# Outer stages of a graph network: scalar-vector products formed in two steps

### What is the reference?

```python
u0 = einsum('nu,nv,uvw->nw',    xs, a0, Wu_ss) * c + einsum('nui,nvi,uvw->nw', xv, a1, Wu_vv) * c_
u1 = einsum('nu,nvi,uvw->nwi',  xs, a1, Wu_sv) * c1 \
   + einsum('nui,nv,uvw->nwi',  xv, a0, Wu_vs) * c1
```

### What was edited?

The scalar-vector paths (sv: x scalar times a vector; vs: x vector times a scalar) are computed in another order. Before, all pairs x_u a_v were formed on VectorE and contracted with the weights on TensorE. After, TensorE first contracts the weights with the scalar factor (`mix`: for sv over u of xs, for vs over v of a0), which gives for each node a 32 x 32 matrix spread as 128 x 8 rows; VectorE multiplies it by the repeated vector factor for each of the three components, and TensorE sums over the remaining index with matrices of zeros and ones (`sum_v`, `sum_u`). For sv VectorE reads the matrix from PSUM; for vs ScalarE first copies it to SBUF (`mixT`). The sums have one set of PSUM banks instead of two, the freed pair holds `mix_ps`, `odd` is double-buffered at six chunks, and some tiles move into unused parts of `acc` and `base`. In blocks 4 to 9 `odd` now comes before `even`. The weights of sv and vs are loaded raw in stage e0 and reordered there by ScalarE.

```diff
+            sv = [(2 * k + vb, net.sum_v[:, b, :], (k, (3 * vb + k) % 4)) for vb in range(2) for k in range(3)]
+            plan += [("even", ss), ("odd", sv)]
...
+            vs = [(2 * wb + uu, net.sum_u[:, wb, :], (k, 2 * wb + uu)) for wb in range(2) for uu in range(2)]
+            plan += [("odd", vv), ("even", vs)]
...
-        odd = net.sb(f"{tag}_odd", [P, 12, GN], F32, c)
+        odd = net.sb(f"{tag}_odd", [P, 2, 6, GN], F32, c)
...
-        us_ps = [net.ps(f"{tag}_us_ps{s}", [P, 512], c) for s in range(2)]
-        uv_ps = [net.ps(f"{tag}_uv_ps{s}", [P, 2, GN], c) for s in range(2)]
+        us_ps, uv_ps = net.ps(f"{tag}_us_ps", [P, 512], c), net.ps(f"{tag}_uv_ps", [P, 2, GN], c)
+        mix_ps = [net.ps(f"{tag}_mix_ps{s}", [P, 2, GN], c) for s in range(2)]
...
-                    if has(j, u, -2):
-                        pe.wait_ge(usum_ready, g - 1)
+                    if has(j, u, -1):
+                        pe.wait_ge(usum_ready, g)
...
+            def mix(j, u, r):
+                g = 2 * j + u
+                if r == 0:
+                    pe.wait_ge(opsT_ready, g + 1)
+                if r == 4:
+                    pe.wait_ge(a_ready, g + 1)
+                if r < 2 and has(j, u, -1):
+                    pe.wait_ge(mixT_ready, 4 * g)
+                elif r >= 6:
+                    pe.wait_ge(mixT_ready, 4 * g + r - 5)
+                elif r >= 2:
+                    pe.wait_ge(prod_ready, NP_ * g + done(r - 2, "odd"))
+                x = xa[0:S0, u, 0 if r < 4 else 1, :]
+                for h in range(2):
+                    last = mm(mix_ps[r % 2][:, h, :], lay["mixed"][0 if r < 4 else 2][:, r % 4, h, :], x)
+                last.then_inc(mix_done, 1)
...
                 for b in range(NXB):
+                    if b < 4:
+                        mix(j, u, b + 2)
+                    elif b == 4:
+                        mix(j, u, 6)
+                        mix(j, u, 7)
+                    elif b >= 8 and coming:
+                        mix(*after, b - 8)
                     sum_up(j, u, b)
...
+            def keep_mix(j, u, m):
+                g = 2 * j + u
+                if has(j, u, -1):
+                    act.wait_ge(prod_ready, NP_ * g)
+                act.wait_ge(mix_done, NR * g + 4 + m + 1)
+                copy(mixT[:, 2 * m:2 * m + 2, :], mix_ps[m % 2][:, :, :]).then_inc(mixT_ready, 1)
...
                 if has(j, u, 1):
                     front(*at(j, u, 1))
+                keep_mix(j, u, 0)
+                keep_mix(j, u, 1)
                 if has(j, u, -1):
                     deviation(*at(j, u, -1))
+                keep_mix(j, u, 2)
+                keep_mix(j, u, 3)
+                if has(j, u, -1):
                     prepare(*at(j, u, -1))
...
+                    if kind == "odd" and b < 4:
+                        dve.wait_ge(mix_done, NR * g + b + 1)
+                        to = odd[:, b % 2, 0:6, :].rearrange("p (k v) n -> p k v n", v=2)
+                        one = mix_ps[b % 2][:, :, :].unsqueeze(1).broadcast_to([P, 3, 2, GN])
+                        two = ar[:, 4:10, :].rearrange("p (k v) n -> p k v n", v=2)
+                    elif kind == "even" and b >= 4:
+                        h = (b - 4) % 2
+                        dve.wait_ge(mixT_ready, 4 * g + 2 * h + 2)
+                        to = even[:, b % 2, 0:4, :].rearrange("p (w i) n -> p w i n", i=2)
+                        one = mixT[:, 4 * h:4 * h + 4, :].rearrange("p (i w) n -> p i w n", w=2)
```

More of the change, by code:

```diff
@@ L101, in constants @@
     net.gather_k = net.sb("gather_k", [P, 3, VD])
+    net.sum_v = net.sb("sum_v", [P, 4, V0])
+    net.sum_u = net.sb("sum_u", [P, 2, V0])
     with net.stage() as c:
@@ L105, in constants @@
         pad_i = net.sb("pad_i", [P, ER], I32, c)
+        split_i = net.sb("split_i", [P, 2], I32, c)
+        split_f = net.sb("split_f", [P, 2], F32, c)
         no_key = net.sb("no_key", [P, ER], I32, c)
@@ L110, in constants @@
         ident_made = net.sem("ident_made", c)
+        split_made = net.sem("split_made", c)
         pad_zero = net.sem("pad_zero", c)
@@ L134, in _ @@
             dve.tensor_copy(net.ramp[:, :], ramp_i[:, :])
-            dve.tensor_copy(net.part[:, :], part_i[:, :]).then_inc(floats_made, 1)
+            dve.tensor_copy(net.part[:, :], part_i[:, :])
+            dve.tensor_scalar(split_i[:, 0:1], part_i[:, :], int(math.log2(VP)), None, ALU.logical_shift_right)
+            dve.tensor_scalar(split_i[:, 1:2], part_i[:, :], VP - 1, None, ALU.bitwise_and).then_inc(split_made, 1)
+            dve.wait_ge(split_made, 1)
+            dve.tensor_copy(split_f[:, :], split_i[:, :]).then_inc(floats_made, 1)
             dve.wait_ge(floats_made, 1)
@@ L143, in _ @@
                 dve.tensor_copy(net.merge[half, :], net.ident[half, half])
+            for wb in range(4):
+                dve.tensor_scalar(net.sum_v[:, wb, :], net.ramp[:, 0:V0], float(-UP * wb), split_f[:, 0:1],
+                                  ALU.add, ALU.is_equal)
+            for wb in range(2):
+                dve.tensor_scalar(net.sum_u[:, wb, :], net.ramp[:, 0:V0], float(-VP * wb), split_f[:, 1:2],
+                                  ALU.add, ALU.is_equal)
             for h in range(3):
@@ L767, in collect_stage @@
         agg_ps = [net.ps(f"{tag}_agg_ps{s}", [P, 512], c) for s in range(2)]
+        mixed = [lay["mixed"] for lay in layers if "mixed" in lay]
+        raw = [[net.sb(f"{tag}_raw{n}{m}", [S0, V0, V0], F32, c) for m in range(2)] for n in range(len(mixed))]
         acc_zero = net.sem(f"{tag}_acc_zero", c)
@@ L817, in _ @@
                     n += 1
+            for (_, sv, _, vs, _), (raw_sv, raw_vs) in zip(mixed, raw):
+                act.dma_start(raw_sv[:, :, :], sv).then_inc(weights_loaded, 16)
+                act.dma_start(raw_vs[:, :, :], vs.rearrange("u v w -> v u w")).then_inc(weights_loaded, 16)
+                n += 2
             act.wait_ge(weights_loaded, 16 * n)
+            for (to_sv, _, to_vs, _, factor), (raw_sv, raw_vs) in zip(mixed, raw):
+                for vb in range(2):
+                    act.activation(to_sv[:, :, vb, :].rearrange("p a (w v) -> p a w v", v=VP),
+                                   raw_sv[:, vb * VP:(vb + 1) * VP, :].rearrange("p v (a w) -> p a w v", w=UP),
+                                   ACT.Copy, scale=factor)
+                for wb in range(2):
+                    act.activation(to_vs[:, :, wb, :].rearrange("p a (u w) -> p a u w", w=VP),
+                                   raw_vs[:, :, wb * VP:(wb + 1) * VP].rearrange("p (a u) w -> p a u w", u=UP),
+                                   ACT.Copy, scale=factor)
             for lay in layers:
@@ L1203, in _, with outer_schedule @@
             steps(pe, body)
-def outer_schedule(lay):
+def outer_schedule(net, lay):
     w = {k: v[0] for k, v in lay["chunks"].items()}
@@ L1215, in outer_schedule, with outer_stage, done @@
         if b < 4:
-            first = [(2 * v + uu, w["ss"][:, 2 * b + uu, v, :], "ab"[uu]) for v in range(4) for uu in range(2)]
-            second = [(4 * k + 2 * vi + uu, w["sv"][:, 2 * b + uu, vi, :], (k, (6 * vi + 3 * uu + k) % 4))
-                      for vi in range(2) for uu in range(2) for k in range(3)]
+            ss = [(2 * v + uu, w["ss"][:, 2 * b + uu, v, :], "ab"[uu]) for v in range(4) for uu in range(2)]
+            sv = [(2 * k + vb, net.sum_v[:, b, :], (k, (3 * vb + k) % 4)) for vb in range(2) for k in range(3)]
+            plan += [("even", ss), ("odd", sv)]
         else:
             k, ub = (b - 4) // 2, 2 * ((b - 4) % 2)
-            first = [(2 * v + uu, w["vs"][:, ub + uu, v, :], (k, (2 * v + uu) % 4)) for v in range(4) for uu in range(2)]
-            second = [(2 * vi + uu, w["vv"][:, ub + uu, vi, :], "ab"[uu]) for vi in range(2) for uu in range(2)]
-        plan += [first, second]
+            vv = [(2 * vi + uu, w["vv"][:, ub + uu, vi, :], "ab"[uu]) for vi in range(2) for uu in range(2)]
+            vs = [(2 * wb + uu, net.sum_u[:, wb, :], (k, 2 * wb + uu)) for wb in range(2) for uu in range(2)]
+            plan += [("odd", vv), ("even", vs)]
     return plan
-def outer_stage(net, tag, nxt, lay, prep, acc, C, table, made=False):
+def outer_stage(net, tag, nxt, lay, prep, acc, C, table, spare, y, made=False):
     nc = net.nc
-    plan = outer_schedule(lay)
+    plan = outer_schedule(net, lay)
     NP_ = len(plan)
     NXS = NXB // 2
+    NR = 8
+    def done(b, kind):
+        return next(n for n in (2 * b, 2 * b + 1) if plan[n][0] == kind) + 1
     with net.stage() as c:
@@ L1238, in outer_stage @@
         xnew = net.sb(f"{tag}_xnew", [P, 2, GT, D], F32, c)
-        usum = net.sb(f"{tag}_usum", [P, 4, GN], F32, c)
         xa = net.sb(f"{tag}_xa", [P, 2, 3, GN], F32, c)
@@ L1243, in outer_stage @@
         even = net.sb(f"{tag}_even", [P, 2, 8, GN], F32, c)
-        odd = net.sb(f"{tag}_odd", [P, 12, GN], F32, c)
-        y = net.sb(f"{tag}_y", [P, GT, D], F32, c)
```

(75 more changed lines are left out.)

### Where does the old version spend its time?

How to read it: one execution, slowest core, us unless ns; L and a number is a source line. 1 busy time by engine, 2 the same in 40 slices (tenths; PEclk the granted TensorE clock), 3 DMA queues, 4 the chain that set the end, 5 groups by cost and what they waited for, 6 DMA issues and landing times. The chain is left out here.

```text
span 7026.9 us, 110156 instructions
## 1 busy us (share of the span) xinstructions
PE 5144.0 (73%) x24940; PEld 3068.8 (44%) x24941; DVE 5244.9 (75%) x11149; ACT 1892.7 (27%) x6590; POOL 3588.4 (51%) x3482
## 2 busy tenths in 40 slices
PE   5177767679788788888877777777688756666666
PEld 4033333278344355555555555555344423333334
DVE  9677777667799889999844555554699978778874
ACT  2122222200011133333322222222111134444433
POOL 0177777700000077777724777777000077777771
PEclk9988888889898899999977998998899988888886
DMA  2344544488322233333342333335433223223234
GB/s 65 92 142 135 139 136 134 127 270 276 102 94 100 70 84 87 87 87 87 85 53 62 77 76 76 77 76 70 93 101 106 88 76 77 75 77 78 77 73 60
DMA packets 687284, 693.46 MB, mean 99 GB/s; under 512 B 350501, under 2 KB 597011, under 8 KB 687023
## 3 DMA queue, kind: packets, MB, share of 16 engines
q0 software_dynamic: 166656, 344.94, 19.6%
q1 hardware_dynamic: 427094, 286.00, 14.1%
q10 hardware_dynamic: 93414, 61.10, 3.8%
HBM read 555.46 MB, written 113.95 MB: 95 GB/s over the span
## 5 line engine op out<-in xcount | busy, mean ns | idle before, releaser
L967 POOL DMA_INDIRECT e_rows<-table,e_far x2640 | 2741.7, 1039 | 2737.9 <-ACT e_far L978 1939.4
L1198 PE MATMUL e_agg_ps<-e_msg,e_hot 128*128 128x385 f32 (+1 forms) x3520 | 1441.5, 559 | 569.0 <-DVE e_msg L1107 485.8
L1198 PEld LDWEIGHTS e_agg_ps<-e_msg,e_hot 128*128 128x128 f32 x3520 | 719.0, 215 | 1196.4 <-issue 912.3
L750 POOL DMA_INDIRECT made<-sp_made,sp_place x832 | 845.1, 1016 | 566.9 <-DVE sp_made L721 319.7
L610 PE MATMUL sp_row_ps<-tab,sp_hotT 128*128 x1664 | 777.2, 622 | 339.9 <-DVE sp_hotT L693 339.8
L1192 PE MATMUL e_agg_ps<-e_msg,e_hot 128*128 128x288 f32 x1760 | 670.1, 466 | 183.7 <-DVE e_msg L1087 183.4
L610 PEld LDWEIGHTS sp_row_ps<-tab,sp_hotT 128*128 128x128 f32 x1664 | 350.1, 219 | 766.4 <-issue 766.4
L1644 DVE TENSOR_TENSOR n_even<-n_xrep,n_arep 128x2048 f32<-128x2048 f32 x260 | 593.9, 2284 | 57.7 <-DMA n_xrep<-n_flat 57.7
L1644 DVE TENSOR_TENSOR n_odd<-n_xrep,n_arep 128x3072 f32<-128x3072 f32 (+1 forms) x260 | 538.9, 2073 | 80.7 <-PE n_us_ps L1377 80.3
L1092 DVE TENSOR_TENSOR e_prod<-e_rows,e_recs 128x384 f32<-128x384 f32 x660 | 401.7, 664 | 225.1 <-DMA e_rows<-table,e_far 224.8
L1187 PE MATMUL e_agg_ps<-e_rows,e_hot 128*128 128x160 f32 x1760 | 441.6, 336 | 148.6 <-DMA e_rows<-table,e_far 132.2
(11 more groups left out here) (320 smaller groups left out, 7588.0 us busy)
## 6 DMA issues: line engine op xcount, KB each, us to landing
e_recs<-made SPq DMA_DIRECT2D x220, 400.0 KB
n_xrep<-n_flat SPq DMA_DIRECT2D x520, 128.0 KB
sp_keyb<-dst_row ACTq DMA_DIRECT2D x416, 128.0 KB
e_rows<-table,e_far POOLq DMA_INDIRECT x2640
n_arep<-n_flat SPq DMA_DIRECT2D x260, 128.0 KB
e_recs<-rec_dst SPq DMA_DIRECT2D x440, 46.0 KB
made<-sp_made,sp_place POOLq DMA_INDIRECT x832
sp_recs<-rec_dst SPq DMA_DIRECT2D x416, 23.0 KB
```

The source lines that it names most:

```text
L750: pool.indirect_dma_start(made, bass.IndirectOffsetOnAxis(ap=place[:, u, q:q + 1], axis=0), to[:, u % SO, q, :], None).then_inc(stored[u % ...
L967: pool.indirect_dma_start(rows[:, u, q, :], None, table[0:NT * P, :], bass.IndirectOffsetOnAxis(ap=far[:, u, q:q + 1], axis=0))\
L1198: last = pe.matmul(agg_ps[m][:, 0:C], hot[:, m, q, :], msg[:, m, q, 0:C], start=(q == 0), stop=(q == JB - 1))
```

### How fast was the old version?

| what | value |
|---|---|
| median of 3 runs | 6999.56 us (6980.34 to 7006.38) |
| the profiled execution's own time | 7028.66 us |
| its span | 7026.9 us |
| VectorE (DVE) busy over the span | 75% |
| TensorE (PE) busy | 73% |
| ScalarE (ACT) busy | 27% |
| GpSimd (POOL) busy | 51% |
| stage n0, by its products | about 1,810 to 2,430 us |
| stage n2, by its products | about 4,980 to 5,620 us |

### What was predicted before the run?

VectorE was taken to bound both outer stages before, TensorE after: about 41 to 42 us a group plus a partly hidden stall and a little for the ring, 42.5 us; 6.1 us times 26 is 159 us, so 6840 us (6720 to 6930).

### What happened to the run time?

The edit saved 1.5% of the run time.

The kernel after takes 6885.7 us (median of 4 runs, 6872.12 to 6900.29) against 6995.05 us before on the same chip: a ratio of 0.9845, 95% interval 0.9823 to 0.9866, or 109 us less. The span of the profiled execution fell from 7026.9 to 6886.0 us; that pair differs by more than the medians, so I go by the two outer stages themselves. (A misprint in the diff above: `mixT` is rearranged "p (i w) n -> p w i n".)

The account below looks back on a forecast made before the run.

Parts of the forecast that it names:

- VectorE's work: Outer stages, products of a group of 256 nodes: 43.6 us before, 30.8 us after, so VectorE sheds 12.8 us a group.
- VectorE bound before, TensorE after: Both outer stages: VectorE, 90% busy or more, binds before; TensorE is expected to bind after, at about 41 to 42 us.
- The forecast's own terms: TensorE in a group: busy 39 to 42 us before, plus 7.8, minus 5.9, put at about 41 to 42 us.
- The price of the contractions: TensorE, each group: 16 full-width products gained, 0.49 us for each of two passes, plus 7.8 us.
- The saving on narrow matmuls: TensorE, each group: 48 narrow products lost, 0.12 us for each quarter-width one, four abreast, minus 5.9 us.
- The new ring TensorE, ScalarE, VectorE in mid-group adds a little: Mid-group in the outer stages: passing results from TensorE over ScalarE to VectorE adds a little; no size of its own given.
- The forecast of 42.5 us: Period of a group in the outer stages after the change: 42.5 us, 6.1 us less, times 26 is 159 us.
- The stall on the single set of sum banks: Each group's end: the next group waits for ScalarE's two copies of 0.6 us, partly hidden behind the first contractions.
- The rival: Outer stages: TensorE and VectorE wait in turn, period 52 us, kernel 7090 us; slower was given 0.05.
- the period before, read as 48.6 us: Group period in the outer stages before the change: 48.6 us, from 20.6 products of 2048 elements in 100 us.

### Why was the prediction right in direction and half too large in size?

6840 us was forecast, a gain of 159 us; 6885.7 us was measured, a gain of 109 us, within the range of 6720 to 6930.

The main cause: the change takes 12.5 us of busy time a group off VectorE, which had bound the two outer stages, and TensorE becomes the bound; besides, the contractions now go from TensorE, partly by way of ScalarE, to VectorE and come back as products, and this ring of waits holds TensorE up. So a group of 256 nodes falls only from 48.35 to 44.18 us. With the waits between TensorE, ScalarE and VectorE cut and all matmuls kept, TensorE was busy for 99% of the stages and a group took 40.7 us; with half of the scalar-scalar matmuls left out instead, the kernel gained 66.3 us, and with half of VectorE's scalar-scalar products left out only 21.5 us. 26 groups at 4.17 us are 108.3 us, which the stage lengths show.

- VectorE's work: forecast 30.8 us of products a group, measured 30.8 us. Reading one operand from PSUM cost nothing: 1536 elements took 1.75 us.
- VectorE bound before, TensorE after: right. TensorE was put at 41 to 42 us a group for its own work; with the ring cut it takes 40.7 us. That this came out so well is in part luck. The forecast's own terms, 39 to 42 us busy before the change, plus 7.8 for the contractions, minus 5.9 for the narrow matmuls saved, make 41 to 44 us; the two changes measured 8.4 and about 4.3 us (the next two points), so 4.1 us were added where 1.9 had been put. Against that, the 39.5 us that TensorE was busy in a group before were spent at a granted clock of 0.91 and 0.95, the 40.7 us at 0.99.
- The price of the contractions: 16 full-width matmuls were put at 7.8 us, and two of them occupy 1.05 us in the timeline (2139.15 to 2140.20), 8.4 us for all. Leaving them out, with the ring already cut, took the kernel from 6803.7 to 6713.8 us.
- The saving on narrow matmuls was forecast in proportion to their number, 5.9 us a group. It was about 4.3 us, four blocks with 0.44 us and six with 0.43 us less. For the scalar-vector sums the forecast was too much: 24 instructions occupied 1.43 us before and 12 occupy 0.99 us now. The likely cause, argued and not tried: the outputs lie in four quarters of 32 partitions, and six matmuls fall on them as 2, 2, 1, 1, so the fullest quarter still takes two in a row where it took three. For the vector-scalar sums, which went from two in each quarter to one, the time nearly halved (16 instructions in 1.00 us, 8 in 0.57 us); and 6 instructions of the linear term, one matmul in each of three quarters, took 0.56 us (2140.78 to 2141.34). The Trainium skill's page "TensorEngine Tiling (Array Packing)", "Key Properties", has the tiles of the array work independently; these rows agree with it, and with a burst that lasts as long as its fullest quarter.
- **The step that failed: "The new ring TensorE, ScalarE, VectorE in mid-group adds a little".** The forecast of 42.5 us had 0.5 to 1.5 us a group for this and for the single set of sum banks. The ring costs 3.4 us a group by the traces and 3.2 us by the medians: with its waits and ScalarE's copies cut, both stages fell from 1148.8 to 1059.3 us and the kernel to 6803.7 us. At its core are two waits of TensorE in each group of ten blocks: 1.2 us ahead of block 6, after VectorE had waited for ScalarE's copies, and 1.4 us at the group's start, where a contraction that needs block 0's second product stands ahead of block 0's sums. With only the copies and the waits for them cut, the first of the two went and the stages fell by 21.8 us; with only the waits between the contractions and VectorE's scalar-vector products cut, the second went and they fell by 34.0 us.
- The stall on the single set of sum banks, which the forecast set ahead of the ring, is hidden: ScalarE's copies end just before TensorE's wait for the product does, and with the ring cut, where the contraction no longer waits, the wait for the copies was 0.3 us at most.
- What no step had: the clock. With the ring TensorE's granted clock was 0.96 and 0.98 over the two stages, and the same matmuls took 26.8 us longer than at 0.99 without it; in these two traces that is a third of the ring's price. That the waits bring the clock down is likely and not shown: with one of the two left in, the clock was 0.95 in one stage and 0.99 in the other, for the same 15.3 us of waits.
- The rival, in which VectorE and TensorE wait for each other in turn and a group takes 52 us, did not come: the waits in turn are there, but with them a group takes 44.2 us, 3.4 us more than without.

The size of the miss: 26 x (44.2 - 42.5) = 44 us from the period after, and 6 us from the period before, read as 48.6 us where the stages' mean was 48.35.

### What carries over to other kernels?

When work moves off the engine that binds, set the next engine's own time as the new floor, and then count each place where a result now goes from engine to engine and back inside one period: here the floor (40.7 us) was forecast well, in part by luck, and the handovers (3.4 us) were not. Cut such a ring whole in an experiment, not only half by half: here the idle time added up from the halves, the busy time did not. Price work at the clock that its rows had, and expect another when the engine gets busier. And don't price a burst of narrow matmuls by their number alone; see how they fall on the quarters of the array.

### What was not expected of the hardware?

With all matmuls kept and one or two waits of no more than 1.5 us in a group of 43 to 44 us, TensorE's granted clock was 0.94 to 0.99 over a stage; with none it was 0.99 in both stages. The means hide two levels: in n0 after the change the clock stood at 0.50, 1.2 GHz, from about 2084 to 2098 us, and TensorE had last waited 8 us before it fell. Removing either wait saved about 32 us of idle time, but the busy time of the matmuls fell, by 26.8 us, only when both were gone. The product that reads PSUM ran at the same rate as the one from SBUF: 1.75 us for 1536 elements in either case.
